# Squares of seven blocks as three bf16 parts made by GpSimd, in a two-layer box-sum kernel on eight cores

**Profiler page.** One profiled execution on the slowest core, in us unless ns is written; L12 is line 12 of the kernel. 1 busy time (PEld: TensorE's weight loads), 2 busy tenths in 40 slices (PEclk: granted clock), 3 DMA queues, 4 the chain that ended last, 5 costly groups with the idle time before them and its releaser, 6 DMA issues.

```text
span 964.6 us, 24165 instructions; the slowest of 8 cores (961.3 to 964.6 us)
## 1 busy us (share of the span) xinstructions
PE 835.2 (87%) x9986; PEld 819.2 (85%) x9986; DVE 841.9 (87%) x1149; ACT 730.4 (76%) x1252; POOL 722.3 (75%) x389
## 2 busy tenths in 40 slices
PE   0000399999999999999999889999999999999997
PEld 0000289999999999999999769999999999999997
DVE  4878877999999999999999958888888888888888
ACT  0000089888889888988886369999999999999985
POOL 0000168999999999999988557888888888888884
PEclk9999999999999999999999999999999999999999
DMA  9999402244445555200000002554545454222224
GB/s 292 341 335 338 159 2 91 68 169 158 160 171 181 182 181 181 91 2 2 2 2 2 1 1 91 180 180 173 178 173 180 171 180 172 86 86 85 86 81 170
DMA packets 9901, 129.86 MB, mean 135 GB/s; under 512 B 1216, under 2 KB 1472, under 8 KB 2240
## 3 DMA queue, kind: packets, MB, share of 16 engines
q1 hardware_dynamic: 9792, 128.31, 38.4%
HBM read 74.24 MB, written 54.07 MB: 133 GB/s over the span
## 4 chain that ended last, share of the span: by engine, by line
PE 75%; DVE 10%; DMA 10%; ACT 3%; issue 1%; SPq 1%; ACTq 0%; DVEq 0%
PE t_ps L617 21%; PE num_ps L692 21%; PE s_ps L653 17%; PE den_ps L673 14%; DMA tile<-x_dram 6%; DMA band_c<-bands_c_dram 4%; DVE stats L729 3%; DVE den_ps L805 2%; DVE shared L814 2%; DVE shared L821 1%; DVE mid L858 1%; ACT shared L513 1%; PE num_ps L563 1%; ACT shared L519 1%; ACT square L454 1%
## 5 line engine op out<-in xcount | busy, mean ns | idle before, releaser
L386 POOL TENSOR_TENSOR low<-mid 128x1024 bf16<-128x1024 f32 (+3 forms) x131 | 242.8, 1854 | 63.7 <-DVE mid L858 63.7
L617 PE MATMUL t_ps<-band_w,square 128*128 128x130 f32 (+1 forms) x2048 | 252.3, 276 | 2.4 <-DVE mid L858 1.6
L692 PE MATMUL num_ps<-band_c,sT 128*128 128x120 f32 (+1 forms) x2048 | 253.2, 277 | 1.0 <-DVE tile L837 1.0
L617 PEld LDWEIGHTS t_ps<-band_w,square 128*128 128x128 f32 (+1 forms) x2048 | 238.8, 187 | 3.7 <-DVE mid L858 1.8
L692 PEld LDWEIGHTS num_ps<-band_c,sT 128*128 128x128 f32 (+1 forms) x2048 | 239.0, 192 | 1.2 <-issue 1.2
L464 ACT ACTIVATE top<-t_ps,rvar_col 128x512 bf16<-128x512 f32 (+1 forms) x256 | 172.8, 688 | 41.1 <-PE t_ps L617 27.5
L729 DVE BATCH_NORM_STATS2 stats<-tile 128x6 f32<-128x384 f32 (+3 forms) x357 | 166.7, 523 | 24.9 <-DMA tile<-x_dram 24.9
L805 DVE SCALAR_TENSOR_TENSOR den_ps<-den_ps,shared 128x960 f32<-128x960 f32 (+1 forms) x129 | 143.1, 1109 | 48.7 <-ACT shared L519 48.4
L379 POOL TENSOR_TENSOR tile<-tile,shared 128x960 f32<-128x960 f32 x64 | 142.8, 2231 | 43.8 <-DVE shared L821 43.8
L858 DVE SCALAR_TENSOR_TENSOR mid<-t_ps,rvar_col,top 128x1024 f32<-128x1024 f32 (+3 forms) x131 | 164.0, 1254 | 11.3 <-ACT top L464 6.7
L513 ACT ACTIVATE shared<-den_ps 128x480 f32<-128x480 f32 (+1 forms) x254 | 131.4, 551 | 55.3 <-DVE den_ps L843 54.6
(11 more groups left out here) (71 smaller groups left out, 1116.7 us busy)
## 6 DMA issues: line engine op xcount, KB each, us to landing
tile<-x_dram SPq DMA_DIRECT2D x24, 2112.0 KB, 26.1
out_dram<-tile SPq DMA_DIRECT2D x15, 2112.0 KB, 7.8
first_layer_out<-tile SPq DMA_DIRECT2D x9, 2112.0 KB, 14.7
tile<-first_layer_out SPq DMA_DIRECT2D x9, 2112.0 KB, 9.8
tile<-x_dram SPq DMA_DIRECT2D x2, 1056.0 KB, 38.3
out_dram<-tile SPq DMA_DIRECT2D x3, 528.0 KB, 2.7
out_dram<-tile SPq DMA_DIRECT2D x2, 264.0 KB, 2.0
band_w<-bands_w_dram SPq DMA_DIRECT2D x1, 512.0 KB, 38.1
```

Of the source, the lines that this page charges most:

```text
L386: nc.gpsimd.tensor_tensor(low[q % 2][0:n, bank], mid[q % 2][0:n, bank], top_half(mid[q % 2][0:n, :])[:, bank], ALU.subtract).then_inc(low_ ...
L617: last = nc.tensor.matmul(t_ps[0:n, into:into + WN], square[visit % 2][:, e * BSEG + (2 * b + r) * HALVES + j, 0:n], band_w[:, 1, j, at:at ...
L692: last = nc.tensor.matmul(num_ps[:, b * BANK + s * m:b * BANK + (s + 1) * m], sT[q % 2][0:n, pixels], band_c[0:n, at:at + m], start=(s == ...
```

**Timings so far.**

| | before |
|---|---|
| median of 3 runs | 966.06 us |
| profiled execution | 966.43 us, span 964.6 us on the slowest core |
| TensorE matmul busy | 835.2 us (87%) |
| VectorE busy | 841.9 us (87%) |
| ScalarE busy | 730.4 us (76%) |
| GpSimd busy | 722.3 us (75%) |
| 760 to 860 us (layer 1): TensorE, VectorE, ScalarE, GpSimd | 100.00, 89.14, 91.86, 88.28 us of 100 |
| mean granted TensorE clock | 0.995 |

**Reference program.**

```python
def conv(x):                                  # window (1, 5, 20): 5 along W, 20 along the channels
    s = box_sum(box_sum(x, 1, 1), 2, 5)
    num = box_sum(s * s, 3, 20)
    d = box_sum(box_sum(box_sum(x * x, 1, 1), 2, 5), 3, 20)
    return nan_to_num(num / (d * norm), nan=1.0)

for layer in range(2):                        # x is (2, 256, 256, 384) float32
    x = x + conv(group_norm(x, groups=32))    # group_norm over H, W and 12 channels
```

**Modification.** In the last block of every second tile of layer 1 from the third on (q = 75, 83, ..., 123, seven blocks), the squares are no longer one f32 operand of t's matmuls but three bf16 ones: the top half of each f32 word, read in place; the top half of square_mid, which GpSimd makes as square minus its top half; and square_low, which GpSimd makes as square_mid minus its top half. The band is a bf16 copy, made once by VectorE. TensorE waits for square_low before t of such a block.

```diff
+        square_mid = sb("square_mid", [P, BSEG, IN[1]])
+        square_low = sb("square_low", [P, BSEG, IN[1]], BF16)
+        band_sb = sb("band_sb", [P, HALVES, W], BF16)
...
+        def squares_in_thirds(q):
+
+            return q >= NBLOCK + 2 * BLOCKS and q % (2 * BLOCKS) == BLOCKS - 1
+
+        def square_thirds_until(q):
+
+            return sum(squares_in_thirds(p) for p in range(q + 1))
...
+                def cut_square_mid(q):
+                    visit, e = divmod(q, BLOCKS)
+                    k = square_thirds_until(q)
+                    rows = square[visit % 2][:, e * BSEG:(e + 1) * BSEG, 0:IN[1]]
+                    pool.wait_ge(tile_squared, sum(square_groups(u // TILES) for u in range(visit + 1)
+                                                   if u % TILES >= CENTRED_VISITS))
+                    if k > 1:
+                        pool.wait_ge(t_summed, 2 * (q - 2 * BLOCKS) + 2)
+                    nc.gpsimd.tensor_tensor(square_mid[:, :, 0:IN[1]], rows, top_half_rows(rows), ALU.subtract
+                                            ).then_inc(square_mid_cut, 1)
+
+                def cut_square_low(q):
+                    mid_rows = square_mid[:, :, 0:IN[1]]
+                    pool.wait_ge(square_mid_cut, square_thirds_until(q))
+                    nc.gpsimd.tensor_tensor(square_low[:, :, 0:IN[1]], mid_rows, top_half_rows(mid_rows), ALU.subtract
+                                            ).then_inc(square_low_cut, 1)
...
                             cut_rows_low(q + 2)
                         if q + 3 < end and in_thirds(q + 3):
                             cut_rows_mid(q + 3)
+                        if q + 2 < end and squares_in_thirds(q + 2):
+                            cut_square_low(q + 2)
+                        if q + 3 < end and squares_in_thirds(q + 3):
+                            cut_square_mid(q + 3)
...
+                    if squares_in_thirds(q):
+                        pe.wait_ge(square_low_cut, square_thirds_until(q))
                     for b in range(2):
                         wait_squared(pe, q, b)
                         for r in range(2):
                             for j in range(HALVES):
                                 at = HALF_COL[j]
                                 into = b * BANK + r * W + at
-                                last = nc.tensor.matmul(t_ps[0:n, into:into + WN],
-                                                        square[visit % 2][:, e * BSEG + (2 * b + r) * HALVES + j, 0:n],
-                                                        band_w[:, 1, j, at:at + WN], start=(r == 0 and j == 0),
-                                                        stop=(r == 1 and j == HALVES - 1), skip_group_check=True)
+                                seg = (2 * b + r) * HALVES + j
+                                whole = square[visit % 2][:, e * BSEG:(e + 1) * BSEG, 0:n]
+                                if squares_in_thirds(q):
+                                    parts = (top_half_rows(whole)[:, seg], top_half_rows(square_mid[:])[:, seg, 0:n],
+                                             square_low[:, seg, 0:n])
+                                    band = band_sb[:, j, at:at + WN]
+                                else:
+                                    parts, band = (whole[:, seg],), band_w[:, 1, j, at:at + WN]
+                                for i, part in enumerate(parts):
+                                    last = nc.tensor.matmul(t_ps[0:n, into:into + WN], part, band,
+                                                            start=(r == 0 and j == 0 and i == 0),
+                                                            stop=(r == 1 and j == HALVES - 1 and i == len(parts) - 1),
+                                                            skip_group_check=True)
                         last.then_inc(t_summed, 1)
...
+                        nc.vector.tensor_copy(band_sb[:], band_w[:, 1, :, :])
```

More of the change, by code:

```diff
@@ L171, in similarity_layers_kernel @@
         rows_low_cut = sem("rows_low_cut")
+        square_mid_cut = sem("square_mid_cut")
+        square_low_cut = sem("square_low_cut")
         t_summed = sem("t_summed")
```

**Predicted.** TensorE was taken to bound layer 1, so GpSimd delays reaching it are paid in full. Seven blocks at 6.2 - 0.5 + 1.7 us give 52 us, so 966 + 52 = 1018 us, range 1004 to 1024.

**Effect.** The edit cost 5.7% of the run time.

The kernel takes 1021.39 us after the change (median of 5 runs, 1021.24 to 1021.69) against 966.37 us before in the same job: ratio 1.0566, 95% interval 1.0555 to 1.0578, so 55.0 us slower, or 7.86 us for each of the seven changed blocks. The forecast was 1018 us, range 1004 to 1024.

A forecast was written before the change was run, and what follows sets the result against it.

The forecast's parts named there:

- The stall: Ahead of t in each changed layer 1 block, TensorE idles about 6.2 us waiting for GpSimd's second cut.
- nothing would be given back later: In layer 1 after each wait of about 6.2 us, no time is recovered, as TensorE is the limit again at once.
- The saving: In t of the seven blocks, three bf16 parts replace f32: about 0.5 us less a block, 3.5 us in all.
- The clock: Behind each TensorE wait, a lower granted clock adds about 1.7 us: 1.5 in t, the rest in den.
- The doubt about weights of 120 columns: In t's bf16 matmuls, weight loads of 120 columns instead of 128 may be slower: up to 1022 us.
- The rival, GpSimd's load: In layer 1, GpSimd is too full for 3.5 us more, wherever the cuts stand; no chance given.
- The strongest other side: Cuts ready before t, GpSimd's 0.7 us idle a round absorbs them, shorter t remains: 962.5 us; chance of faster 0.03.

**Why the prediction was right: a stall at the head of the round, and a clock that falls in it.**

The main cause: in each of the seven blocks TensorE's first matmul of t waited for GpSimd's last cut of the squares, which was placed two rounds ahead (in round q for block q + 2) where t needed it three rounds ahead. The seven gaps are 42.8 us in the trace after, and with both cuts issued one round earlier and nothing else changed the kernel took 971.96 us instead of 1021.39. Two more terms complete the sum, the clock and the shorter t.

- **The stall, forecast 6.2 us a block.** GpSimd's instructions, laid end to end, were to finish the second cut 6.2 us after t could start. In the trace the round with the stall took 12.37 us (12.56 once) from one t to the next instead of 6.12: 6.25 us a block, 43.9 us in all. The idle gaps read 6.1 us, as they are counted from the modelled end of the last matmul. The times agree: the kernel with the stall filled by matmuls whose sums nothing reads lost 40.3 us, and with the 3.6 us that the shorter t gives back that is 43.9 us. It was also forecast that nothing would be given back later, and this held: from the second round behind a stall on TensorE took its usual 6.12 us again.
- **The saving, forecast 0.5 us a block.** With three bf16 matmuls a segment and no cuts the kernel took 962.42 us against 966.06, 0.52 us a block; in the trace t shrank from 1.79 to 1.37 us.
- **The clock, forecast 1.7 us a block: the term that was too small.** It was taken over from a shorter gap, of 1.64 us, between the layers, where t took 3.44 us instead of 1.95. With the stall filled by matmuls the granted clock stayed at 1.00 and the kernel took 1006.33 us, so the clock cost (55.0 - 40.3)/7 = 2.1 us a block. 7 x 0.4 = 2.8 us is most of the difference between the 55.0 us measured and the 7 x 7.4 = 51.8 us forecast. The 2.1 us is a mean over unlike stalls: on the profiled core the round behind a stall took from 7.07 to 8.51 us, against 5.75 us at full clock, so the clock took 1.3 us of one and 2.8 us of another.
- **The doubt about weights of 120 columns** (a forecast of up to 1022 us with slow loads) came to nothing: at full clock such a load takes 131 to 134 ns in the traces, one of 128 columns 98 ns, but the bf16 matmuls of 120 and of 128 columns both take 220 ns and start 57 ns apart. The time came near 1022 us for another reason, the costlier clock. The Trainium skill, "TensorE: Matmul & The Clock Gate", section "Weight-path perf modes — Fast Weight Load (FWL) and DoubleRow", says that the fast load is on when the weights are 128 and the type is not FP32; by that rule the 120 columns lose it, and the traces agree with it in the load's own time, 134 against 98 ns, and not in the kernel's.
- **The rival, GpSimd's load.** GpSimd was 88% busy in this layer and had to fit 3.5 us more a block, which could have looked like the cause. The cuts made and not used cost 6.6 us. The cuts with a free round between them, and used, cost nothing that can be measured: ratio 0.9996, 95% interval 0.9986 to 1.0005. So of the 55 us the stall made 43.9, the clock 14.7, and the shorter t took back 3.6. GpSimd's load costs something only when the stall does not hide it.
- **The strongest other side, 962.5 us if the cuts are done in time.** The time without any cuts is that, 962.42 us. But with the cuts made and in time the kernel came to the time before and not below it: GpSimd's 0.7 us free a round did not take them up whole, and short waits of s used up what t saved.
- **Where the 1.7 us came from, and the luck in it.** The row between the layers was of the slowest core. The same gap of 1.64 us stood on all eight cores before, and only on three of them did the clock fall behind it; on the other five t took 2.04 us, as the row of core 4 below shows. Behind the changed kernel's gaps of 6.1 us the clock was at half on all eight cores, all seven times. So the row showed that the clock can fall behind a gap, and not that it must, nor how long it stays low; that 1.7 us came as near to 2.1 us as it did is partly luck.

```profile
564.88 2.04 PE L617 MATMUL t_ps<-band_w,square 128*120 128x130 f32 x16 [1.64 <-DVE mid L858]
```

**What to carry to other kernels.**

When work for an operand is put on another engine, find the first instruction that reads it and count back in the producer's own order: here the same two subtractions cost 55 us, 6 us or nothing, by where they stood. Here the operand that opens the consumer's round needed one round more of lead than those read later in it, and an engine with 0.7 us free a round took an extra 1.75 us without a net loss only where a free round followed. A gap of several microseconds ahead of TensorE cost its length and what the lower clock took from the work behind it, here a third more. Before a price is taken over from one place in a trace, look whether the same place shows it on the other cores.

**What the runs showed of the hardware that was not expected.**

- Stalls of one length did not cost one price: after gaps of 6.1 us the clock, on the profiled core, came back between some 2.9 and 5.9 us after t had started. It fell while the engine was still idle, between some 1.6 and 4.5 us into the gap.
- After the gap of 1.64 us between the layers the clock of three cores was at half and that of five was not, in the same execution; t took 3.44 us on the slowest core and 2.04 us on core 4.
- Six matmuls of 512 columns (twelve records, 5.33 us), followed by an idle 0.87 us, held the clock at 1.00.
- At half clock the bf16 matmuls of t started 109 ns apart, at full clock 57 ns: with 120 weight columns against 130 moving ones the slower load did not show in the spacing, at either clock.
